# A fused embedding, attention and expert kernel: two heads share each 32-row strip, the routing and a normalisation are placed elsewhere, and half of the first expert's gate and up products is computed before the last image's weighted sum

### Which function is being tuned?

```python
def reference(x, txt, ...):          # x: (16, 3, 96, 96), txt: (16, 77, 256)
    z = layernorm(patches_of_16x16(x)) @ W_proj + b_proj      # 36 patches, 768 -> 256
    z = concat(cls_token, layernorm(z)) + pos_emb
    h = concat(z, txt)                                        # (16, 114, 256)
    n = layernorm(h)
    k_eff = (W_dq.T @ W_uq.T @ W_uk)                          # 16 heads of 16
    v_eff = (W_uv.T @ W_o.T)
    c_kv = n @ W_dkv.T                                        # 128 latents
    q = n @ W_dq.T @ W_uq.T
    attn = softmax(causal(q @ k_eff per head @ c_kv / 4))
    h = h + attn @ c_kv @ v_eff per head
    n = layernorm(h)
    w = routing weights of 8 experts: sigmoid(n @ Wr / temperature), a zone, its fallback top 2, normalised
    return h + sum over e of w[e] * ((silu(n @ Wg[e]) * (n @ Wu[e])) @ Wd[e])
```

### What does the change do?

Two heads now fill each strip of 32 partitions. The key projection is written out twice by ScalarE, each time scaled by a column of ones and zeros that keeps one of the two heads (`head_keys`), and the queries once by VectorE. A pair of images takes two projections of queries and keys instead of four; a score group takes 8 calls with twice the columns instead of 16. The latents have two buffers, and the values are projected a turn later. The steps of the first chunk's routing, the normalisations and transposes of images 4 to 7 before the experts, and some start-up steps change their places. The last normalisation's reciprocal roots go from VectorE to GpSimd, and GpSimd's subtraction for the low part of an expert's weights is cut into three. The gate and up products of the first expert's first 128 hidden columns are computed into `proj_b` and `proj_a`, the gate half at the end of image 14's turn and the up half before the last weighted sum.

```diff
 STRIP = 32
 NB = 4
-AW = 3 * C + 2 * NB * 128
+AW = 5 * C
 AQ = 3 * C
-AK = AQ + NB * 128
...
-        qk = [sb(attention, f"qk{b}", [128, 2, NB, TG]) for b in range(2)]
+        cdh = [sb(attention, f"cdh{b}", [128, 2, TG], F32R) for b in range(2)]
+        cdl = [sb(attention, f"cdl{b}", [128, 2, TG], F32R) for b in range(2)]
+        head_keys = [sb(attention, f"head_keys{b}", [128, 2, 2, TG]) for b in range(2)]
         vals = [sb(attention, "vals0", [T, 2, NH, VW])]
         probs = sb(attention, "probs", [T, NB, TC])
...
-        def strips(w, at):
-
-            return w[:, at:at + NB * 128].rearrange("p (h x) -> p h x", x=STRIP)[:, :, 0:HS]
+        def by_strips(w, at, a):
+
+            return w[:, at:at + C].rearrange("p (t i a d) -> p t i a d", t=2, i=NB, a=2)[:, :, :, a, :]
+
+        def in_order(x, a):
+            return x.rearrange("p (t a i d) -> p t a i d", t=2, a=2, i=NB)[:, :, a, :, :]
...
+        def gate_up_bank(n, m, part):
+
+            if n == 0 and m == 0:
+                return (proj_b, proj_a)[part][:, 0:TC]
+            return ring[m][:, part * 512:part * 512 + TC]
+
...
-        CHAINS = ((1, 3), (3, 6), (Z_COL[2], Z_COL[3]), (Z_COL[3], Z_COL[4] + 1), (H_COL[9], Z_COL[5] + 1),
-                  (0, 4), (H_COL[12], NCOL), (4, 8))
-        THIRD = (5, 7)
+        CHAINS = ((1, 3), (Z_COL[1], Z_COL[1] + 1), (3, 5), (Z_COL[2], Z_COL[3]), (5, 6), (Z_COL[3], Z_COL[4] + 1),
+                  (H_COL[9], Z_COL[5] + 1), (0, 4), (H_COL[12], NCOL), (4, 8), (8, NI))
+        PATCH = (0, 2, 4)
+        THIRD = (7, 9, 10)
+        PIECES = 3
         SPLITS = (4, 6, 8, 10, 12)
...
+                for i in range(PIECES):
+                    part = slice(i * EW // PIECES, (i + 1) * EW // PIECES)
+                    pool.tensor_tensor(expert_cols(wl, e)[:, part], stage[:, part], expert_cols(wh, e)[:, part].bitcast(F32),
+                                       ALU.subtract).then_inc(wl_ready, 1)
...
+                if n == 0:
+                    scales(10)
...
                 act.wait_ge(cd_ps, g + 1)
-                after(act, v_ps, g)
-                act.copy(cdh[:, :, :], two_tiles(proj_a)).then_inc(cdh_ready, 1)
-
-            def qk_out(g, s):
-                act.wait_ge(qk_ps, 4 * g + s + 1)
+                after(act, v_ps, g - 1)
+                act.copy(cdh[g % 2][:, :, :], two_tiles(proj_a)).then_inc(cdh_ready, 1)
+
+            def keys_out(g):
+                act.wait_ge(qk_ps, 2 * g + 2)
                 after(act, st_ps, 2 * g - 2)
-                act.copy(qk_tiles(g, s), two_tiles(qk_bank(s))).then_inc(qk_act, 1)
+                if g == 0:
+                    act.wait_ge(halves_set, 2)
+                for a in range(2):
+                    act.activation(head_keys[g % 2][:, a, :, :], two_tiles(qk_bank(1)), ACT.Identity,
+                                   scale=halves[:, a:a + 1]).then_inc(keys_ready, 1)
 
...
                         weights_high(SPLITS.index(n))
-                if n == 11:
-                    inhibition_exp(0)
+                if n == 10:
+                    distance_exps(0)
                 if n == 12:
-                    distance_exps(0)
+                    act.wait_ge(scales_ready, 10)
+                    x2_norm(2)
+                if n == 14:
+                    weights_transposed(0)
+                    x2_norm(3)
+            x2_high(3)
...
-                dve.wait_ge(qk_ps, 4 * g + s + 1)
+            def queries_out(g):
+                dve.wait_ge(qk_ps, 2 * g + 1)
                 after(dve, st_ps, 2 * g - 2)
-                dve.tensor_copy(qk_tiles(g, s), two_tiles(qk_bank(s))).then_inc(qk_dve, 1)
+                dve.tensor_copy(queries[g % 2][:, :, :], two_tiles(qk_bank(0))).then_inc(queries_ready, 1)
...
                     if n == 8:
                         x2_low(1)
+                if n == 10:
+                    distances(0)
+                if n == 11:
+                    in_zone(0)
+                if n == 12:
+                    largest(0, 8)
+                if n == 13:
+                    largest(0, 9)
+                if n == 14:
...
                         tokens_in(t)
                     token_moments(12, NI)
-                    seeds(6)
-                if n == 10:
+                    seeds(8)
+                if n == 9:
                     dve.wait_ge(descend_set, NE)
                     logits(0)
-                if n == 11:
-                    distances(0)
...
                     third_moments(NI - 1)
-                    third_norm(8, 8)
+                    third_aggregates(8, 8)
...
                     pe.wait_ge(cdl_ready, g + 1)
+                    if g == G - 2:
+                        pe.wait_ge(lg_ready, 1)
+                else:
                     after(pe, v_ready, g)
-                    if g == G - 2:
-                        pe.wait_ge(lgT_ready, 1)
-                elif s == 2:
-                    pe.wait_ge(qk_act, 2 * g + 1)
-                elif s == 3:
-                    pe.wait_ge(qk_dve, 2 * g + 1)
                 for k in range(2):
-                    at = (AQ, AK)[which] + (2 * (s % 2) + k) * 128
+                    at = (AQ, AK)[s] + k * 128
                     last = three_pass(pe, qk_bank(s)[:, k * TG:(k + 1) * TG], attw_h[:, at:at + 128], attw_l[:, at:at + 128],
-                                      cdh[:, 1 - which, :], cdl[:, 1 - which, :], True, True)
+                                      cdh[g % 2][:, 1 - s, :], cdl[g % 2][:, 1 - s, :], True, True)
                 last.then_inc(qk_ps, 1)
 
             def project_v(g):
...
+                    ch, cl = (x[g % 2][:, 0, m * T:(m + 1) * T] for x in (cdh, cdl))
                     o = proj_b[0:T, m * C:(m + 1) * C]
                     pe.matmul(o, ch, veff(attw_h), start=True, stop=False)
                     pe.matmul(o, ch, veff(attw_l), start=False, stop=False)
                     last = pe.matmul(o, cl, veff(attw_h), start=False, stop=True)
...
-                b, m = (n // 2) % 2, n % 2
-                q, k = (qk[b][STRIP * i:STRIP * (i + 1), w, j, m * T:(m + 1) * T] for w in range(2))
-                w, x = (q, k) if q_first else (k, q)
-                return pe.matmul(bank(i)[0:T, j * T:(j + 1) * T], w, x, start=False, stop=(j == NB - 1),
-                                 skip_group_check=True)
+            def queries_of(n, i, t):
+                m = n % 2
+                return queries[(n // 2) % 2][strip(i), t, m * T:(m + 1) * T]
+
+            def keys_of(n, i, t):
+                m = n % 2
+                return head_keys[(n // 2) % 2][strip(i), :, t, m * T:(m + 1) * T]
 
...
-                        last = score_part(n, i, j, True)
+                        last = pe.matmul(bank(i)[0:T, 2 * t * T:2 * (t + 1) * T].rearrange("p (a k) -> p a k", a=2),
+                                         queries_of(n, i, t), keys_of(n, i, t), start=False, stop=(t == 1), skip_group_check=True)
                 last.then_inc(s_ps, 1)
...
                     for i in range(NB):
-                        last = score_part(n, i, j, False)
+                        last = pe.matmul(bank(i)[0:T, j * T:(j + 1) * T], keys_of(n, i, j // 2)[:, j % 2, :],
+                                         queries_of(n, i, j // 2), start=False, stop=(j == NB - 1), skip_group_check=True)
...
 
+            def half_product(n, m, part):
+                c, e = n // NE, n % NE
+                for k in range(KT):
+                    last = three_pass(pe, gate_up_bank(n, m, part), expert_w(wh, e, part, k, m), expert_w(wl, e, part, k, m),
+                                      x2_chunk(x2h, k, c), x2_chunk(x2l, k, c), k == 0, k == KT - 1)
...
-                        project_qk(p, 2)
-                        project_qk(p, 3)
-                        project_v(p)
+                        project_qk(p, 0)
+                        project_qk(p, 1)
...
                 if n % 2 == 1:
-                    p = (n + 3) // 2
+                    p = (n + 1) // 2
                     if p < G:
-                        project_qk(p, 0)
-                        project_qk(p, 1)
-                    if n in (7, 11, 13):
-                        x2_transposed((0, 2, 3)[(7, 11, 13).index(n)])
+                        project_v(p)
+                    if n in (7, 13):
+                        x2_transposed(0 if n == 7 else 2)
+                    if n == 9:
+                        logits_back(0)
                 else:
                     p = (n + 4) // 2
                     if p < G:
                         tokens_transposed(p)
-                    if n == 10:
-                        logits_back(0)
                     if n == 14:
                         weights_back(0)
+                        pe.wait_ge(wh_ready, 1)
+                        pe.wait_ge(wl_ready, PIECES)
+                        pe.wait_ge(x2l_ready, 2)
+                        pe.wait_ge(v_ready, G)
+                        half_product(0, 0, 0)
+            x2_transposed(3)
```

(76 more changed lines are left out.)

205 lines of the change are left out of this document (96 added, 109 removed).

### What does the profiler show before the change?

The page is one execution under the profiler, slowest core; times in us unless marked ns, Lnnn a source line. Parts: engine busy times, 40 slices in busy tenths (PEclk is TensorE's granted clock), DMA queues, the critical chain, the costliest instruction groups (busy, mean ns, idle before and its releaser), DMA issues.

```text
span 456.2 us, 9920 instructions
## 1 busy us (share of the span) xinstructions
PE 414.2 (91%) x4029; PEld 363.0 (80%) x4029; DVE 258.0 (57%) x562; ACT 187.1 (41%) x326; POOL 147.3 (32%) x185
## 2 busy tenths in 40 slices
PE   3988989999899947598999999999999999999993
PEld 2777678887788826487899988998999999999992
DVE  4687866767956775437478523666344444444442
ACT  5333436565566532353773325523232232323220
POOL 4224114343433230035634423323323332423240
PEclk9999999999999987598999999999999999999999
DMA  8640000020210220032130201201212111030101
GB/s 211 189 147 12 14 1 23 3 71 7 70 45 31 70 70 3 1 63 49 63 111 20 43 22 22 83 23 21 43 42 61 42 20 43 22 82 21 42 0 41
DMA packets 12441, 22.26 MB, mean 49 GB/s; under 512 B 1939, under 2 KB 10559, under 8 KB 12268
## 3 DMA queue, kind: packets, MB, share of 16 engines
q1 hardware_dynamic: 12396, 21.63, 17.6%
HBM read 19.09 MB, written 1.93 MB: 46 GB/s over the span
## 4 chain that ended last, share of the span: by engine, by line
PE 80%; DVE 9%; ACT 4%; issue 3%; DMA 2%; POOL 1%; POOLq 0%; SPq 0%; DVEq 0%; ACTq 0%
PE ring L88 11%; PE ring L89 11%; PE ring L90 11%; PE ring L1436 5%; PE proj_a L88 4%; PE proj_a L90 4%; PE proj_a L89 4%; PE trans L88 3%; PE trans L90 3%; PE trans L89 3%; PE psY L1509 2%; PE ring L1356 2%; DVE mx L1035 2%; DMA wproj<-in_W_proj 2%; ACT probs L741 2%
## 5 line engine op out<-in xcount | busy, mean ns | idle before, releaser
L641 POOL TENSOR_TENSOR hf<-sg,wu 128x456 f32<-128x456 f32 x64 | 74.7, 1172 | 155.3 <-DVE wu L1243 114.2
L88 PE MATMUL ring<-x2h,expert_w_hi 128*128 128x456 f32 x256 | 95.3, 372 | 2.2 <-DVE wu L1243 2.2
L89 PE MATMUL ring<-x2h,expert_w_lo 128*128 128x456 f32 x256 | 95.0, 371 | 0.0
L90 PE MATMUL ring<-x2l,expert_w_hi 128*128 128x456 f32 x256 | 94.3, 368 | 0.0
L1243 DVE TENSOR_TENSOR wu<-ring,wb 128x456 f32<-128x456 f32 x64 | 40.1, 632 | 86.5 <-PE ring L90 72.5
L856 ACT ACTIVATE sg<-ring 128x456 f32<-128x456 f32 x64 | 35.3, 552 | 109.0 <-PE ring L90 108.9
L1250 DVE TENSOR_TENSOR hl<-hf,hh 128x456 fp32r<-128x456 f32 x64 | 53.0, 836 | 23.1 <-ACT hh L863 21.9
L88 PEld LDWEIGHTS ring<-x2h,expert_w_hi 128*128 128x128 f32 x256 | 48.4, 189 | 7.5 <-issue 2.5
L90 PEld LDWEIGHTS ring<-x2l,expert_w_hi 128*128 128x128 f32 x256 | 48.4, 189 | 5.0
L89 PEld LDWEIGHTS ring<-x2h,expert_w_lo 128*128 128x128 f32 x256 | 48.5, 189 | 4.5
L863 ACT CAST hh<-hf 128x456 fp32r<-128x456 f32 x64 | 36.2, 572 | 36.4 <-POOL hf L641 36.3
(11 more groups left out here) (236 smaller groups left out, 738.4 us busy)
## 6 DMA issues: line engine op xcount, KB each, us to landing
wb<-routing_rows SPq DMA_DIRECT2D x32, 228.0 KB, 3.1
stage<-in_expert_weights SPq DMA_DIRECT2D x8, 768.0 KB, 4.8
praw<-in_patches SPq DMA_DIRECT2D x5, 324.0 KB
out_tokens<-res SPq DMA_DIRECT2D x4, 384.0 KB
h<-in_txt SPq DMA_DIRECT2D x2, 616.0 KB
raw<-in_attn_weights SPq DMA_DIRECT2D x1, 1024.0 KB, 15.5
wproj<-in_W_proj SPq DMA_DIRECT2D x1, 768.0 KB, 8.1
h<-emb SPq DMA_DIRECT2D x16, 36.0 KB
```

Of the source, the lines that this page charges most:

```text
L88: pe.matmul(out, whi, xhi, start=first, stop=False)
L89: pe.matmul(out, wlo, xhi, start=False, stop=False)
L90: return pe.matmul(out, whi, xlo, start=False, stop=last)
L641: pool.tensor_tensor(hf[m][:, :], sg[m][:, :], wu[m][:, :], ALU.mult).then_inc(hf_ready, 1)
```

### How long did it take before?

| What | Before |
| --- | --- |
| median of 3 runs | 457.46 us (456.9 to 460.91) |
| the profiled execution's own time; its span | 457.9 us; 456.2 us |
| TensorE, VectorE, ScalarE, GpSimd busy | 91%, 57%, 41%, 32% of the span |
| one maximum (VectorE), one exponential (ScalarE); two of each for an image | 1099 ns, 929 ns |
| 84 to 96 us: TensorE busy, granted clock | 10.96 of 12 us, 1.00 |
| 132 to 144 us: TensorE busy, granted clock | 12.00 of 12 us, 1.00 |
| 144 to 156 us: TensorE busy, granted clock | 11.62 of 12 us, 1.00 |
| 164 to 168 us: TensorE busy, granted clock | 0.30 of 4 us, 0.97 |
| 168 to 172 us: TensorE busy, granted clock | 1.54 of 4 us, 0.50 |
| 184 to 188 us: TensorE busy, granted clock | 0.21 of 4 us, 0.50 |
| 196 to 205 us: gate and up matmuls, start to start | 0.20 us |
| 228 to 440 us: TensorE busy, granted clock | 212.00 of 212 us, 1.00 |

### What happened to the run time?

Change in run time: -5.6%.

| | Before | After |
| --- | --- | --- |
| median of 4 runs | 457.18 us (456.88 to 460.91) | 432.15 us (431.2 to 433.43) |
| ratio, with its 95% interval | | 0.944 (0.938 to 0.949) |
| span of the profiled execution | 456.2 us | 429.5 us |
| TensorE, VectorE, ScalarE, GpSimd busy | 91%, 57%, 41%, 32% | 93%, 57%, 43%, 36% |

A forecast was written before the change was run, and what follows sets the result against it. TensorE was taken to bound the kernel from 60 to 160 us, then to wait on VectorE. Gains of 10.6, 1.6, 6, 2.5 and 3 us, less 3 us of new waits, gave 20.7 us off: 437 us, between 427 and 447.

The forecast's parts named there:

- Routing out of the way: Last images: TensorE waits 8.2 us for the maxima and 4.1 us for the routing; moving the routing steps takes off 6 us.
- 96 projection matmuls fewer: Query and key products: 12 matmuls fewer for each pair of images, 0.11 us apart, so 10.6 us leave TensorE.
- new waits on the shared score tiles: Scores and transposed scores share one ring; two maxima and two exponentials lie before their successors, adding 3 us of waits.
- Fewer weight loads in the scores: Score groups of 1.04 us: as many columns, half the weight loads; 0.1 us off each of 16, 1.6 us.
- Half products in the waits: Last images: twelve gate and up matmuls, 0.20 us apart, move into what is left of TensorE's waits, 2.5 us off.
- The last normalisation's chain off VectorE: Third normalisation: the long rsqrt chain goes to GpSimd, whose subtraction comes in three pieces; 3 us off.
- The subtraction in three pieces: GpSimd's 3.51 us subtraction, beside the third normalisation's chain, is cut in three; counted within that chain's 3 us.
- The slower end: New waits in every image halve the granted clock; a quarter of the middle stretch costs some 25 us: 463 us.

### Why was the prediction right, and which of its terms were off?

The forecast was 437 us, 427 to 447, with 0.92 for faster; 432.15 us were measured. The sum of its terms was 20.7 us, and 25.0 came. That the sum came so near is in part luck: the largest miss was offset by terms put too large, and two gains were not in it. **The main cause of the measured gain is not the smaller arithmetic but the place of the first chunk's routing steps on VectorE**: with these steps alone put back between one image's division and the next image's maximum, the changed kernel took 448.1 us, 16.0 us more; moved alone in the kernel before, they took off 12.5 us (ratio 0.973, 446.4 us against 459.75 beside it). The old place cost twice: the steps stood ahead of the maxima that TensorE waits for, and the first of them collided with GpSimd's subtraction and took 3.29 us instead of 0.18, 3.1 of the 6.0 us of the longest wait. No run took the collision away and left the steps at their place, so what each costs by itself stays open; the 4.1 us wait for the routing weights had no collision.

- *Routing out of the way, forecast 6 us: this is the term that failed.* It was taken as half of 12.3 us of waits (8.2 for the maxima, 4.1 for the routing weights). The last four images gained 14.2 us, and moving the routing steps alone gave 12.6 of them. The halving was a guess without a row: 10.0 us of the waits went, and 2.3 were left. And the clock was left out of the sum: TensorE's idle windows had brought it to 0.50, so that the score group after the wait of 6 us took 1.92 us instead of 1.03. With the steps moved it was 1.00 throughout these images, and the 2.6 us by which 12.6 exceeds the waits fit that.
- *96 projection matmuls fewer, 10.6 us, less 3 us of new waits on the shared score tiles: 7.6 us net.* The price was right, and the net within what the runs can tell. With the projections computed twice in the changed kernel the time was 440.7 us, 8.6 us more (7.3 by the ratios to the kernel before), and a step between images that holds a pair's projections took 8.6 us instead of 7.3, which is 12 matmuls at 0.11 us. In the change three such steps gained 0.8 to 1.0 us each, as a part of it turned into waits: TensorE waited 4.1 us for the maxima between image 0 and image 11 instead of 2.2. That stretch gained 5.4 us, about 4.2 of them by the projections; in the last images the doubled ones cost 1.3 us (28.6 against 27.2).
- *What the forecast overlooked between image 0 and image 11.* It took TensorE for the bound from 60 to 160 us, busy for 91 to 100%; from 108 to 120 us, which its rows left out, it was busy for 9.66 of 12 us. There GpSimd's uncut subtraction held one step of the normalisation of images 4 to 7 for 3.28 us, and TensorE waited 0.8 us behind it. The step from image 7 to image 8 fell from 10.2 to 7.7 us; with the projections computed twice it was 9.0, so some 1.1 us of the gain are not theirs.
- *Fewer weight loads in the scores, 1.6 us: too large.* A group took 1.00 us instead of 1.04, 0.6 us over 16 images. With as many columns and half the loads it is nearly as long, so the loads were not what bound it here.
- *Half products in the waits, 2.5 us: right for the products, without the clock.* With both put behind the last weighted sum the second expert step came 2.8 us later, and the profiled execution was 3.8 us longer: 2.4 us of products and, by that estimate, 1.4 us of a lower clock (0.60 from 168 to 172 us, 0.84 from 196 to 204). The median was 436.8 us, 4.6 us more, 3.1 by the ratios.
- *The last normalisation's chain off VectorE, 3 us: a little too large.* The wait of 2.17 us and the slow matmuls behind it are gone, but GpSimd does the chain and a subtraction ahead of the next step's product, and TensorE waits 1.71 us behind that. From the first down product to the last step 1.6 us were gained. No run put this part back by itself.
- *The subtraction in three pieces*, part of that same term: some 1.5 us, and at another place. Uncut, the kernel took 433.9 us, 1.75 us more (1.0 by the ratios). From image 11's exponential to image 15's it took 27.1 us, and 27.2 with the cut; from image 6's to image 8's 18.1 us, and 16.7 with the cut, which shortens the held normalisation step from 3.24 to 1.07 us. The same 18.1 us came with subtraction and routing steps both put back, at a granted clock of 1.00, with a wait of TensorE of 1.43 us behind that step. On this the Trainium skill, "SBUF — State Buffer", section "Who interferes with whom", says that a VectorE instruction with two inputs in SBUF and a GpSimd instruction that reads SBUF exclude each other for the whole of the one that was first, and that a reduce of VectorE never does. The traces agree: a routing step with two inputs in SBUF took 3.29 us instead of 0.18 beside a 3.45 us subtraction, and the maxima, a reduce, took 2.12 us beside one as without it. In these runs steps with one input were held too: the normalisation step above, and two of the three routing steps that took 1.14, 0.95 and 1.25 us beside a subtraction in three pieces.
- *The slower end*, new waits in every image that pull the clock to half, with 463 us, came once and not in every image. Ahead of the transposed scores of image 1 a new wait of 1.50 us appeared, the granted clock was 0.86 from 60 to 72 us (1.00 before), and the score group took 1.84 us instead of 1.03. No window of 12 us from 72 to 144 us was below 1.00 in the changed kernel's profile; in the ones with the routing steps back or the subtraction uncut the clock was also 0.86 from 108 to 120 us.

The start gained 3.3 us before the first exponential, of which the forecast had only the halved projections. No run here took the start apart. It spread by 2.5 us between profiled executions of kernels with the new start (50.96 to 53.46 us) and by 1.9 with the old one (55.13 and 57.00), so a gain is there, but what made it is open. The parts put back one by one add up to more than the whole, 16.0 and 8.6 and 4.6 and 1.75 us against 25. By the ratios to the kernel before they are 14.9, 7.3, 3.1 and 1.0 against 25.7, so most of the excess comes from comparing medians that were taken at different times.

### What carries over to other kernels?

Small steps of an engine that is "57% busy" are free or dear by their place alone: put them where that engine waits for another (here between the second maximum and its transpose), never between the release of its input and the result that the bounding engine waits for. Price a wait of TensorE as the wait plus the matmuls behind it at the lower clock, where the rows show that the clock falls. Look in every stretch for a VectorE step that takes several times its usual length beside a GpSimd instruction, also where TensorE seems to be the bound. Cutting the GpSimd instruction into pieces shortened one such step (3.24 to 1.07 us) and did nothing for a chain of small steps (3.29 and 3.34 us), as each step can meet the next piece. The maxima, which read PSUM, were not held at all; letting such an instruction start beside them is what these rows suggest, and no run tried it by itself.

### What did the runs show of the hardware?

Three GpSimd pieces held three successive VectorE steps for 1.14, 0.95 and 1.25 us, 3.34 in all, and one uncut subtraction held one step for 3.29. A TENSOR_SCALAR step of 114x256 fp32 values took 3.24 to 3.28 us beside the uncut subtraction and 1.07 beside the one in three pieces. Score matmuls in 32-row strips with fp32 operands took the same time with 228 columns and half the weight loads as with 114 columns, 1.00 and 1.04 us for a group. The granted clock fell to 0.60 from 168 to 172 us when twelve matmuls, 2.4 us of work, were taken out of TensorE's waits, and was 1.00 with them in place. The same wait of 1.50 us ahead of image 1's transposed scores was followed by a score group of 1.84 us in the changed kernel, of 1.92 with the routing steps put back, and of 1.03, at a granted clock of 1.00, with the projections computed twice.
